# Keys innermost in a linear-attention kernel, a two-key scan, and sources read from PSUM

### What does this kernel compute?

```python
q, k, v = ...                                  # 8 batches, 1024 tokens, 16 heads of 8
q = softmax(q, axis=-1) * Hs ** (-0.5)
k_exp = exp(k - max(k, axis=time))
k_exp_cumsum = cumsum(k_exp, axis=time)
kv_outer = einsum('bhtc,bhtd->bhtcd', k_exp, v)
kv = cumsum(kv_outer, axis=time) / (k_exp_cumsum[..., None] + 1e-09)
xo = einsum('bhtc,bhtcd->bhtd', q, kv)
x = layernorm(x + xo @ W_out.T)
# then: a mixture of 16 experts, a state-space layer, an MLP and a ternary MLP
```

### Which lines change?

1. The outer products lie as head, value, key (the key feature innermost) and not head, key, value; the products with the queries are stored in that order too, so that the reduce over the keys reads neighbours.
2. VectorE sums all 36 groups over the keys (24 before); TensorE only turns the result.
3. For foreign batches the scan takes two keys a step (512 steps and not 1024); the sums at even places are made by an addition on VectorE, the others are copied by ScalarE as before.
4. VectorE reads the queries in PSUM; ScalarE's copy of them goes.
5. For tiles 1 to 7 the normalisation reads the centred outputs in PSUM; ScalarE's copy goes, and the variance is put in bank 7.

```diff
@@ outer (GpSimd)
-                ko = room_of(kexp, t)[:, at].rearrange("p (h c o) -> p h c o", c=HS, o=1)
-                vo = room_of(val, t)[:, at].rearrange("p (h o d) -> p h o d", o=1, d=HS)
-                return pl.tensor_tensor(to.rearrange("p (h c d) -> p h c d", c=HS, d=HS),
+                ko = room_of(kexp, t)[:, at].rearrange("p (h o c) -> p h o c", c=HS, o=1)
+                vo = room_of(val, t)[:, at].rearrange("p (h d o) -> p h d o", o=1, d=HS)
+                return pl.tensor_tensor(to.rearrange("p (h d c) -> p h d c", c=HS, d=HS),
                                         ko.broadcast_to([P, NH, HS, HS]), vo.broadcast_to([P, NH, HS, HS]), ALU.mult)
@@ evac_yc, scale_of (ScalarE); variance (TensorE)
-                a.activation(yc, bank[:, post_bank(t), :], ACT.Copy)
+                if var_bank(t) == post_bank(t):
+                    a.activation(yc, bank[:, post_bank(t), :], ACT.Copy)
-                mm(bank[:, post_bank(t), :], jmat, sq, start=True, stop=True).then_inc(s("var_ps"), 1)
+                mm(bank[:, var_bank(t), :], jmat, sq, start=True, stop=True).then_inc(s("var_ps"), 1)
@@ group_out (TensorE)
-                for i in range(HS):
-                    t_ = mm(to, prod[g % 2][:, i * P:(i + 1) * P], ident, start=(window == 0 and i == 0), stop=(i == HS - 1))
+                t_ = mm(to, xo[g % 2], ident, start=False, stop=True) if window else tp(to, xo[g % 2], ident)
@@ key_sums (VectorE), for foreign batches
+                pairs = kexpT.rearrange("p (i o) -> p o i", o=2)
+                link(v_.tensor_tensor_scan(zT[:, 0:T // 2], pairs[:, 0, :], pairs[:, 1, :], 0.0, ALU.add, ALU.add))
+                before_key = zT[:, 0:T // 2].rearrange("p (j w) -> p w j", w=BLOCK // 2)[:, 1:3, :]
+                key = kexpT.rearrange("p (j r) -> p r j", r=BLOCK)[:, BLOCK - WANT::2, :]
+                v_.tensor_tensor(zq.rearrange("p (w j) -> p w j", w=WANT)[:, 0::2, :], before_key, key, ALU.add).then_inc(
@@ query_shift, normalise (VectorE)
-                v_.tensor_reduce(qmax, heads(qtok), AX, ALU.max).then_inc(s("qmax_done"), 1)
+                v_.tensor_reduce(qmax, heads(bank[:, 5, :]), AX, ALU.max).then_inc(s("qmax_done"), 1)
-                v_.tensor_tensor(heads(qsh), heads(qtok), wide(qmax, HS), ALU.subtract).then_inc(s("qsh_done"), 1)
+                v_.tensor_tensor(heads(qsh), heads(bank[:, 5, :]), wide(qmax, HS), ALU.subtract).then_inc(s("qsh_done"), 1)
-                v_.tensor_tensor(xnorm, yc, rstd, ALU.mult).then_inc(s("xnorm_done"), 1)
+                v_.tensor_tensor(xnorm, centred(t), rstd, ALU.mult).then_inc(s("xnorm_done"), 1)
@@ by_query, over_keys (VectorE)
-                    to = prod[g % 2].rearrange("p (c h d) -> p h c d", h=NH, d=HS)[:, h * nh:(h + 1) * nh]
+                    to = prod[g % 2][:, h * TILE:(h + 1) * TILE].rearrange("p (h d c) -> p h d c", c=HS, d=HS)
-                v_.tensor_reduce(heads(xo[i % 2]), prod[g % 2].rearrange("p (c h d) -> p h d c", c=HS, d=HS), AX,
+                v_.tensor_reduce(heads(xo[g % 2]), prod[g % 2].rearrange("p (h d c) -> p h d c", c=HS, d=HS), AX,
```

More of the change, by code:

```diff
@@ L103, in stack_model @@
             kept_before.append(kept_before[-1] + (not last))
-    by_vector = [CH * t + c for t, c, _, _ in groups if not (t == NF - 1 or c == 2)]
     def batch_of(t):
@@ L214, in stack_model @@
         val = [cw.take(T) for _ in range(2)]
-        qtok = cw.take(TILE)
+        cw.take(TILE)
         qsh, eq, lz, qn, qT, zq = (cw.take(TILE) for _ in range(6))
@@ L441, in post_bank, with var_bank, centred @@
             return 4 if t < NF - 1 else 5
+        def var_bank(t):
+            return 7 if 0 < t < NF - 1 else post_bank(t)
+        def centred(t):
+            return yc if var_bank(t) == post_bank(t) else bank[:, post_bank(t), :]
         def room_of(buffers, t):
@@ L682, in evac_values @@
                     s("val_done"), 1)
[L684 to L687, removed]
             def evac_kexp(t, parts=(0, 1)):
@@ L697, in sums_at_queries @@
                 ge(act, s("z_ps"), t)
-                a.activation(zq.rearrange("p (w j) -> p w j", w=WANT),
-                             zT.rearrange("p (j w) -> p w j", w=BLOCK)[:, BLOCK - WANT:, :], ACT.Copy).then_inc(
+                a.activation(zq.rearrange("p (w j) -> p w j", w=WANT)[:, 1::2, :],
+                             zT[:, 0:T // 2].rearrange("p (j w) -> p w j", w=BLOCK // 2)[:, 2:4, :], ACT.Copy).then_inc(
                                  s("zq_done"), 1)
@@ L737, in scale_of @@
                 act.wait_ge(s("var_ps"), t + 1)
-                a.activation(lnv, bank[:, 4, :], ACT.Ln, bias=eps_c[:]).then_inc(s("lnv_done"), 1)
+                a.activation(lnv, bank[:, var_bank(t), :], ACT.Ln, bias=eps_c[:]).then_inc(s("lnv_done"), 1)
                 act.wait_ge(s("lnv_done"), t + 1)
@@ L760, in _ @@
             key_exp(0)
-            evac_queries(0)
             evac_values(0)
@@ L801, in _ @@
                 if t == 0:
-                    evac_queries(1)
                     key_exp(1)
@@ L832, in _ @@
                     evac_kexp(t + 2)
-                if ahead:
-                    evac_queries(t + 2)
                 if more:
@@ L1101, in turn_kexp @@
                 if t == 0:
-                    pe.wait_ge(s("qtok_done"), 1)
+                    pe.wait_ge(s("qsh_done"), 1)
                 ge(pe, s("zs_done"), t)
@@ L1119, in turn_sums @@
                     pe.wait_ge(s("zq_done"), t - NO + 1)
-                pe.wait_ge(s("qtok_done"), t + 1)
+                pe.wait_ge(s("qsh_done"), t + 1)
                 if t == 0:
@@ L1133, in turn_queries @@
                 else:
-                    pe.wait_ge(s("qtok_done"), t + 2)
+                    pe.wait_ge(s("qsh_done"), t + 2)
                 for c in range(CH):
@@ L1185, in group_out @@
                     ge(pe, s("xoT_sb"), t)
[L1186 to L1189, removed]
+                pe.wait_ge(s("xo_done"), g + 1)
                 to = bank[:, 6, c * P:(c + 1) * P]
@@ L1229, in variance @@
                     return
-                mm(bank[:, post_bank(t), :], jmat, sq, start=True, stop=True).then_inc(s("var_ps"), 1)
+                if t == 1:
+                    pe.wait_ge(s("st_done"), kept_before[-1])
+                mm(bank[:, var_bank(t), :], jmat, sq, start=True, stop=True).then_inc(s("var_ps"), 1)
             def router(t):
@@ L1589, in key_sums @@
                 ge(dve, s("z_ps"), 0 if b == 0 else b + NO - 1)
-                v_.tensor_tensor_scan(zT, one_c[:].broadcast_to([P, T]), kexpT, 0.0, ALU.mult, ALU.add).then_inc(
+                if b == 0:
+                    v_.tensor_tensor_scan(zT, one_c[:].broadcast_to([P, T]), kexpT, 0.0, ALU.mult, ALU.add).then_inc(
+                        s("zT_done"), 1)
+                    return
+                pairs = kexpT.rearrange("p (i o) -> p o i", o=2)
[3 more added lines that the diff above has]
+                v_.tensor_tensor(zq.rearrange("p (w j) -> p w j", w=WANT)[:, 0::2, :], before_key, key, ALU.add).then_inc(
                     s("zT_done"), 1)
@@ L1613, in query_shift @@
             def query_shift(t):
-                dve.wait_ge(s("qtok_done"), t + 1)
+                dve.wait_ge(s("q_ps"), t + 1)
                 ge(dve, s("eq_done"), t)
                 ge(dve, s("qd_done"), t)
-                v_.tensor_reduce(qmax, heads(qtok), AX, ALU.max).then_inc(s("qmax_done"), 1)
+                v_.tensor_reduce(qmax, heads(bank[:, 5, :]), AX, ALU.max).then_inc(s("qmax_done"), 1)
                 dve.wait_ge(s("qmax_done"), t + 1)
-                v_.tensor_tensor(heads(qsh), heads(qtok), wide(qmax, HS), ALU.subtract).then_inc(s("qsh_done"), 1)
+                v_.tensor_tensor(heads(qsh), heads(bank[:, 5, :]), wide(qmax, HS), ALU.subtract).then_inc(s("qsh_done"), 1)
             def query_sum(t):
@@ L1645, in by_query @@
                     dve.wait_ge(s("qn_done"), t + 1)
[L1647 to L1650, removed]
+                ge(dve, s("xo_done"), g - 1)
                 n, nh = P // 2, NH // 2
@@ L1653, in by_query @@
                     dve.wait_ge(s("window_ps"), 2 * g + h + 1)
-                    to = prod[g % 2].rearrange("p (c h d) -> p h c d", h=NH, d=HS)[:, h * nh:(h + 1) * nh]
-                    sums = bank[:, h, :].rearrange("p (h c d) -> p h c d", c=HS, d=HS)
-                    q = qn[:, c * P + h * n:c * P + (h + 1) * n].rearrange("p (h c o) -> p h c o", c=HS, o=1)
+                    to = prod[g % 2][:, h * TILE:(h + 1) * TILE].rearrange("p (h d c) -> p h d c", c=HS, d=HS)
+                    sums = bank[:, h, :].rearrange("p (h d c) -> p h d c", c=HS, d=HS)
+                    q = qn[:, c * P + h * n:c * P + (h + 1) * n].rearrange("p (h o c) -> p h o c", c=HS, o=1)
                     v_.tensor_tensor(to, sums, q.broadcast_to([P, nh, HS, HS]), ALU.mult).then_inc(s("prod_done"), 1)
             def over_keys(g):
-                if g not in by_vector:
-                    return
```

(7 more changed lines are left out.)

### What did one profiled run look like?

How to read it: one execution, slowest core, us unless ns; L and a number is a source line. 1 busy time by engine, 2 the same in 40 slices (tenths; PEclk the granted TensorE clock), 3 DMA queues, 4 the chain that set the end, 5 groups by cost and what they waited for, 6 DMA issues and landing times.

```text
span 579.4 us, 6945 instructions; the slowest of 8 cores (576.0 to 579.4 us)
## 1 busy us (share of the span) xinstructions
PE 507.1 (88%) x2178; PEld 340.7 (59%) x2178; DVE 464.5 (80%) x659; ACT 265.7 (46%) x438; POOL 351.5 (61%) x322
## 2 busy tenths in 40 slices
PE   4878789697789897989999999898899979989797
PEld 3555556364436554446776777575576646766575
DVE  0699898979999999858579868887877787888733
ACT  0352535152423353322744566453454824534886
POOL 3349959998939797820246676668585645565100
PEclk9889789798979999989999999998999998989799
DMA  8700101000100000100000000000000000000001
GB/s 234 236 9 29 36 2 38 0 34 3 37 0 1 36 1 1 38 0 0 1 2 1 2 0 2 0 1 1 2 0 1 0 2 1 2 1 1 0 0 38
DMA packets 3076, 11.45 MB, mean 20 GB/s; under 512 B 416, under 2 KB 1008, under 8 KB 2784
## 3 DMA queue, kind: packets, MB, share of 16 engines
q1 hardware_dynamic: 2448, 9.84, 5.3%
q10 hardware_dynamic: 288, 0.66, 0.4%
q0 software_dynamic: 304, 0.51, 0.3%
HBM read 10.49 MB, written 0.52 MB: 19 GB/s over the span
## 4 chain that ended last, share of the span: by engine, by line
PE 47%; DVE 30%; issue 11%; POOL 4%; ACT 4%; DMA 2%; DVEq 0%; ACTq 0%; POOLq 0%
PE bank L1310 6%; PE bank L1155 5%; PE bank L1311 5%; PE bank L1312 5%; PE bank L1167 3%; DVE work L1875 3%; DVE work L1884 3%; PE bank L1200 3%; DVE work L1634 2%; POOL h_lo L613 2%; DMA shape_c<-in_shape_c 2%; PE bank L1341 2%; PE bank L1150 2%; DVE work L1640 2%; DVE prod_b L1658 2%
## 5 line engine op out<-in xcount | busy, mean ns | idle before, releaser
L613 POOL TENSOR_TENSOR h_lo<-work,h_hi 128x512 fp32r<-128x512 f32 x81 | 105.4, 1303 | 115.4 <-ACT h_hi L862 107.1
L936 ACT ACTIVATE work<-bank,vec 128x512 f32<-128x512 f32 x81 | 55.6, 686 | 86.4 <-PE bank L1312 86.1
L1875 DVE SCALAR_TENSOR_TENSOR work<-bank,vec,work 128x512 f32<-128x512 f32 x81 | 60.8, 750 | 28.0 <-ACT work L936 18.0
L1310 PE MATMUL bank<-t_hi,w_lo 128*128 128x512 f32 x162 | 79.0, 488 | 0.6 <-ACT work L853 0.6
L515 POOL TENSOR_TENSOR x<-work 128x1024 f32<-128x1024 f32 x26 | 56.6, 2179 | 19.5 <-issue 8.6
L1311 PE MATMUL bank<-t_lo,w_hi 128*128 128x512 f32 x162 | 65.6, 405 | 0.0
L1312 PE MATMUL bank<-t_hi,w_hi 128*128 128x512 f32 x162 | 65.3, 403 | 0.0
L515 POOL TENSOR_TENSOR work<-work 128x1024 f32<-128x1024 f32 x23 | 51.7, 2267 | 17.7 <-ACT work L692 11.4
L862 ACT ACTIVATE h_hi<-work 128x512 fp32r<-128x512 f32 x81 | 50.6, 625 | 23.3 <-DVE work L1884 13.8
L1884 DVE TENSOR_TENSOR work<-work,bank 128x512 f32<-128x512 f32 x72 | 49.5, 687 | 14.2 <-PE bank L1341 10.5
L1167 PE MATMUL bank<-work,shape_c 128*128 128x512 f32 x60 | 34.5, 705 | 20.8 <-DVE work L1658 20.8
(11 more groups left out here) (326 smaller groups left out, 1175.2 us busy)
## 6 DMA issues: line engine op xcount, KB each, us to landing
xT<-in_keys_x SPq DMA_DIRECT2D x8, 512.0 KB, 3.5
x<-in_token_x SPq DMA_DIRECT2D x1, 1792.0 KB, 22.4
x<-in_w_moe SPq DMA_DIRECT2D x1, 1728.0 KB, 17.3
x<-in_token_x SPq DMA_DIRECT2D x1, 512.0 KB, 10.0
tern_w<-in_tern_w SPq DMA_DIRECT2D x1, 512.0 KB, 4.6
out<-work SPq DMA_DIRECT2D x4, 128.0 KB, 2.0
w_l<-in_w_l SPq DMA_DIRECT2D x1, 458.0 KB, 22.4
shape_c<-in_shape_c ACTq DMA_DIRECT2D x1, 384.0 KB, 11.6
```

Source lines behind the costliest of these rows:

```text
L613: pl.tensor_tensor(h_lo[v % DEEP][:], hid[v % DEEP], h_hi[v % DEEP][:].bitcast(F32), ALU.subtract).then_inc(s("h_lo_done"), 1)
L936: a.activation(silu[v % DEEP], bank[:, v % 2, :], ACT.Silu, bias=vcol("b1", u) if u < PAIRS else vcol("sb1")).then_inc(s("silu_done"), 1)
L1310: mm(to, w_lo[:, blk, :], hi, start=start, stop=False)
L1875: v_.scalar_tensor_tensor(upb[v % DEEP], bank[:, 2 + v % 2, :], vcol("b3", u) if u < PAIRS else vcol("sb3"), silu[v % DEEP], ALU.add, ALU. ...
```

### How fast was the old version?

| | before |
|---|---|
| median of 3 runs | 581.5 us (581.28 to 583.4) |
| the profiled execution | 581.25 us, span 579.4 us |
| granted clock of TensorE, mean of each core | 0.946 to 0.958 |
| busy over the span | PE 88%, DVE 80%, ACT 46%, POOL 61% |
| busy in 84 to 108 us (24 us) | PE 20.31, DVE 22.40, ACT 11.57, POOL 23.61 |
| busy in 108 to 132 us (24 us) | PE 22.25, DVE 21.33, ACT 8.76, POOL 23.61 |
| busy in 180 to 204 us (24 us) | PE 22.25, DVE 23.21, ACT 10.57, POOL 20.69 |

### Did it help?

Change in run time: +1.5%.

The change makes the kernel slower. It took 590.29 us (median of 5 runs) against 581.69 us before, measured beside it: the ratio is 1.0152, with a 95% interval of 1.0121 to 1.0182. Executions in which cores of one or both dies ran at a lower granted clock than the others, as several kernels show, the one of before too (one of the five took 793.75 us), are left out of the ratios. The profiled execution took 589.71 us; its slowest core has a span of 587.9 us. The cores' mean granted clock was between 0.946 and 0.958 before and is between 0.923 and 0.947 now.

A forecast was written before the change was run, and what follows sets the result against it. A chain through VectorE (14.1 us) then TensorE (12.0 us) was taken to set the 26.15 us period. About 2.2 us for six tiles gave 13; 13 - 2 + 3.5 = 14.5, less 0.5 for waits: 14 us, so 567.5 us, range 560 to 577.

The forecast's parts named there:

- The 12.0 us of a period in which TensorE is the chain: Steady foreign-tile period: window sums, transposes and values on TensorE stay at 12.0 us; freed matmuls beside VectorE work gain nothing.
- The scan over two keys a step: VectorE part of each foreign tile: scan from 3.07 to about 1.55 us, addition costing 0.5 to 0.9, net minus 0.7.
- The normalisation, which reads the centred outputs in PSUM: VectorE part of the period: product falls from 2.65 us beside GpSimd to 0.68, giving back about 2.0 us.
- The reduce over keys: VectorE part of the period: contiguous reads cut the reduce from 1.96 to an estimated 1.2 us, minus 0.75.
- The third group's reduce: VectorE part of each foreign tile: the group so far summed by TensorE now gets a reduce, plus 1.2 us.
- Where GpSimd is busy nearly all the time: Stretch from 84 to 132 us: only half of the gain is taken, a correction of minus 2 us.
- Reading the queries in PSUM: Query_shift holds bank 5 longer, but ends an estimated 3 us before TensorE wants the bank.
- The first two tiles: Start of the attention part, also on VectorE: a gain of 3 to 4 us, entered as 3.5.
- Nothing is left in the last tile: Last tile: TensorE loses four times 1.8 us, but VectorE, filled with gate operations, takes three more reduces; no gain.
- The strongest way to the other side: Rival: reduce stays at 1.96 us, GpSimd's slower outer products set the period, near 588 us; slower by over 0.5%: 0.05.

### Why was the prediction wrong?

The forecast was 567.5 us, 14 us less than before. The kernel took 590.3, 8.6 more.

The main cause is the move of the third group's and the last tile's sums over the keys from TensorE to VectorE. With that one part undone (and the products of these groups stored in the old order again), the kernel took 0.9878 of the time before; with it, 1.0152. So it costs about 16 us. Stretch by stretch, in the median of the eight cores, the profiles of the two kernels differ by 13.8 us: 8.1 in the two steady periods (29.1 and 30.4 us with the sums on VectorE, 25.7 each with them back), 1.7 in the last tile (25.0 and 23.3), and 4.0 over the other stretches, which is not taken apart. The steady periods show three ways in which it costs:

- **The clock.** TensorE loses work that stood just where it otherwise waits. After the change it idles 3.7 us before the window sums of the steady period, its granted clock falls from 1.00 to 0.50, and it stays there for 5.5 us. In a kernel with eight added transposes two cores of one execution sat idle for the same 3.0 us; one kept the clock and one lost it, and the period was 27.58 us on the one and 30.33 on the other. From tile 6 to 7 the fall costs 2.85 us (30.41, and 27.57 at full clock with sixteen transposes added on TensorE), from tile 5 to 6 1.5 us (29.09 and 27.57). From 190 to 290 us the mean granted clock was 0.98 before the change on every core, 0.90 to 0.91 after it, and 1.00 with the sums back on TensorE. The Trainium skill's page "TensorE: Matmul & The Clock Gate", section "What's actually happening", says that the throttled level is the default and activity releases it. The traces agree: the clock is at 0.50 behind 3.7 us without work and at a mean of 0.95 in the 5.0 us of full work that follow those 5.5.
- **The reduce itself.** VectorE gets a reduce of 1.22 us in the part of the period in which it is what all wait for.
- **A wait behind it.** The reduce puts the scan behind a GpSimd addition. Scan and addition take 5.4 us, and 4.6 with the sums back on TensorE: 0.8 us.

For the period from tile 6 to 7 these add up to 4.8 us, where the two kernels differ by 4.7; for the one before it to 3.5, where they differ by 3.4. In the last tile VectorE is also busy with the gates.

Point by point:

- **The 12.0 us of a period in which TensorE is the chain (window sums, transposes, values) are left alone by the change, and the freed matmuls lie beside VectorE work, so they were priced at nothing.** This is the step that failed. The instructions in this part did not change, and the freed matmuls did lie beside VectorE work, but the part took 15.0 us, its first 5.5 us at half clock, because they were gone from the gap in front of it. Work off the critical path had held the clock for work on it.
- **The scan over two keys a step halves to about 1.55 us and the addition beside it costs 0.5 to 0.9: minus 0.7 us per tile.** This step failed too: 3.22 and 2.19 us in a steady period, plus 2.3 us on the 3.11 of before. The sizes were right for VectorE alone (1.22 and 0.63 us where GpSimd was idle), but both operations have two sources in SBUF and each waited for a GpSimd operation first. Putting the long scan back in place of the two took 3.8 us off the changed kernel. With TensorE's sums back as well, the kernels with the long and with the split scan (0.9854 and 0.9878 of the time before) are not told apart.
- **The normalisation, which reads the centred outputs in PSUM, gives back 2.0 us.** Right: 2.65 to 0.68 us. But the wait that it had paid behind GpSimd was paid anew by the addition that now stands ahead of it.
- **The reduce over keys falls to 1.2 us.** Right: 1.22, from 1.96.
- **The third group's reduce adds 1.2 us.** Right in size, 1.22, but it was priced as all that the moved sums cost in a period.
- **Where GpSimd is busy nearly all the time only half of the gain comes.** Right in sum: tiles 2 to 4 took 59.2 us for 61.8, though all of it came from tile 3.
- **Reading the queries in PSUM holds bank 5 longer without harm.** Right as far as the slowest core shows: TensorE sat idle ahead of its transposes of the sums into that bank for 2.0 us in all, 13.0 before.
- **The first two tiles give 3 to 4 us.** Wrong: 84.8 to 85.0 us. The clock does not explain it (a mean of 0.86 to 0.92 over the first 84 us, 0.86 to 0.90 before). It is 84.1 us with the sums back on TensorE and 82.1 with the long scan as well, but 86.1 with the long scan alone put back; the cause stays open.
- **Nothing is left in the last tile.** Wrong: plus 1.8 us. It was said that VectorE, full of gate operations, takes three more reduces, and then no loss was booked for them: they are 3.7 us of work. With the sums back on TensorE the stretch takes 23.3 us again.
- **After the attention part nothing changes.** Not said, but assumed: the stretch took 2.2 us more. On the slowest core TensorE waited 3.3 us for the gates just ahead of it and then worked at a mean granted clock of 0.51 for 14.0 us. That is not shown to be the cause: with TensorE's sums back this stretch began at full clock and its median was still 302.7 us.
- **The strongest way to the other side was a reduce that stays at 1.96 us and slower outer products on GpSimd.** Neither came: 1.22 us, and 2.17 for 2.18. The time named for it, near 588 us, is close to the measured one by chance.

Without the moved sums the rest of the change is worth 1.2% to the better, 7 us, where 14 were forecast for the whole.

### What carries over to other kernels?

Before work is taken off TensorE because it is not on the chain, look at what runs next on TensorE and what stands in the gap: here that work kept TensorE busy until the critical matmuls, and its removal was paid in their clock. Price a VectorE operation with two sources in SBUF by the GpSimd operation that is in progress when it starts, not by its size alone: here splitting one into two added a wait, moving one source to PSUM took one away, and an operation put ahead of the scan changed which GpSimd operation it met (3.11 us became 4.29). And when a layout is changed to make one engine's reads near, look for the engine that reads the same tile the other way.

### What did the runs show of the hardware that was not expected?

- The granted clock does not follow from the length of one gap alone: with TensorE idle for 3.0 us in the same period of one execution, core 3 stayed at 1.00 and core 5 went to 0.50 (a kernel with eight transposes added). Because the time is that of the slowest of eight cores, it takes the unluckier.
- A load of weights with every eighth fp32 element took 337 ns in the median, one of neighbours 192; sixteen of the slow ones filled 3.7 us at a granted clock of 1.00. 48 of them made the last tile 29.0 us and not 23.3.
- A scan took 2.28 us for 1,024 steps and 1.22 us for 512 while GpSimd was idle; beside it the longer one took 2.8 to 4.7 and the shorter 1.8 to 3.7 us.
- Storing products with a large stride or next to each other made no difference to VectorE: 684 ns before, 685 after, the source being in PSUM both times.
